# Edge filters as two rounded passes over stacked high and low rows, with shared roots

## The diff under test

The filter product had 65 fp32 rows (64 scaled attributes and the cutoff for the bias). After it, the scaled attributes are written twice side by side, so that one transpose gives 128 rows; ACT copies all of them rounded (`at_s`), and DVE replaces rows 64 to 127 by what rounding lost. The first pass multiplies these by the rounded weights, stacked twice. The second multiplies 64 rounded attribute rows, and three rows for bias times cutoff (parts stored in DRAM, loaded per block by SP), by the weights' low parts. Both passes are in F32R. Further: one root and one reciprocal serve both layer norms of neighbouring blocks; the bias of the feed-forward is put into the stored receiver rows, so that `edge_z` is one addition instead of two operations; in steps 8 to 56 ACT scales all four output rows, DVE none.

```diff
@@ -142,6 +142,7 @@
     cut = sb("cut", [P, B, 2])
+    cut_hi, cut_lo = (rows_f[:, k, :].bitcast(F32R) for k in range(2))
     tyf = sb("tyf", [P, T])
@@ -223,16 +223,21 @@
     def lp(name, shape, dt=F32):
...
-    atc = lp("atc", [P, 2, RBF + 1])
-    atT = lp("atT", [RBF + 1, EB])
+    atc = lp("atc", [P, 2, 2 * RBF])
+    at_s = lp("at_s", [P, EB], F32R)
+    at_b = lp("at_b", [RBF + 3, 2, EB], F32R)
+    wd_s = lp("wd_s", [P, D], F32R)
+    wd_b = lp("wd_b", [RBF + 3, D], F32R)
+    b3, b3_signed = (lp(n, [RBF + 3, D]) for n in ("b3", "b3_signed"))
+    is_low, sign = (lp(n, [P, 1]) for n in ("is_low", "sign"))
     hot = lp("hot", [P, EB], F32R)
...
     est = lp("est", [P, 2, 6])
-    emv = lp("emv", [P, 2, 2])
-    esd1, er1, ess, esd2, er2 = (lp(n, [P, 2]) for n in ("esd1", "er1", "ess", "esd2", "er2"))
+    moments_e = lp("moments_e", [P, 4, 2])
+    deviations_e, inverse_e = (lp(n, [P, 4]) for n in ("deviations_e", "inverse_e"))
     t2 = lp("t2", [P, 2, D])
@@ -438,7 +446,7 @@
     def split(g):
-        return 3 if not relaxed(g + 1) else 2 if g < AFTER + T - B - B // 2 else 1 if g < AFTER + 35 else 0
+        return 4 if not relaxed(g + 1) else 2 if g < AFTER + T - B - B // 2 else 1 if g < AFTER + 35 else 0
@@ -512,7 +520,7 @@
             sp.dma_start(wd[0:RBF, :], w_dist).then_inc(s_w, 16)
-            sp.dma_start(wd[RBF:RBF + 1, :], b_dist.rearrange("(a n) -> a n", a=1)).then_inc(s_w, 16)
+            sp.dma_start(wd[RBF:2 * RBF, :], w_dist).then_inc(s_w, 16)
             sp.dma_start(tab[:], table).then_inc(s_w, 16)
@@ -557,13 +565,18 @@
         def attribute_load(n):
             par = n % 2
-            after(sp, e_atc, 3 * (n - 1))
+            after(sp, e_ah, 2 * (n - 1))
             if n == B - 1:
...
+        def cutoff_load(n):
+            par = n % 2
+            after(sp, e_wdp, n - 1)
+            sp.dma_start(at_b[RBF:RBF + 3, par, :].bitcast(F32), cut_o[:, EB * n:EB * (n + 1)]).then_inc(l_c[par], 16)
+
@@ -628,13 +641,21 @@
                 sp.dma_start(type_rows.rearrange("(t p) -> t p", p=P), ty_rows[:]).then_inc(s_tys, 16)
+                sp.wait_ge(s_tyc, 3)
+                for k, rows in enumerate((cut_hi, cut_lo, cut_hi)):
+                    sp.dma_start(cut_o[k].rearrange("(t p) -> t p", p=P), rows.bitcast(F32)).then_inc(s_tys, 16)
             if g == AFTER + 33:
-                sp.wait_ge(s_tys, 16)
+                sp.wait_ge(s_tys, 16 * 4)
                 type_load(0)
...
                 attention_load(g - AFTER - 33)
+            if g == AFTER + 34:
+                sp.dma_start(b3[RBF:RBF + 3, :], b_dist.rearrange("(a n) -> a n", a=1).to_broadcast([3, D])).then_inc(s_w, 16)
+                sp.wait_ge(s_tys, 16 * 4)
+                cutoff_load(0)
+                cutoff_load(1)
             if g == AFTER + 38:
@@ -651,6 +672,8 @@
         store(G - 1)
+        cutoff_load(2)
+        cutoff_load(3)
         for i in range(2, B):
@@ -660,10 +683,14 @@
             receiver_load(i)
+            if within(i + 2):
+                cutoff_load(i + 2)
             if within(i + 3):
...
             sp.wait_ge(n_out[q], 16 * len(range(q, G, SLOTS)))
+        for par in range(2):
+            sp.wait_ge(e_sc[par], 32 * len(range(par, B, 2)))
@@ -991,6 +1016,7 @@
             pe.transpose(ps[0:T, A, 0:P], tyf[:], ident[:]).then_inc(s_tyt, 1)
+            pe.transpose(ps[0:T, A, P:2 * P], cut[:].rearrange("p b t -> p (b t)"), ident[:]).then_inc(s_tyt, 1)
@@ -1044,10 +1070,11 @@
         def attribute_columns(n):
-            pe.wait_ge(e_atc, 3 * (n + 1))
-            after(pe, e_atT, n)
+            pe.wait_ge(e_ah, 2 * (n + 1))
+            after(pe, e_atT, 2 * n)
+            after(pe, e_al, n)
             for t in range(2):
-                last = pe.transpose(ps[0:RBF + 1, AT, t * P:(t + 1) * P], atc[:, t, :], ident[:])
+                last = pe.transpose(ps[:, AT, t * P:(t + 1) * P], atc[:, t, :], ident[:])
             last.then_inc(e_atp, 1)
@@ -1059,10 +1086,13 @@
         def filters(n):
-            pe.wait_ge(e_atT, n + 1)
+            pe.wait_ge(e_atT, 2 * (n + 1))
+            pe.wait_ge(e_al, n + 1)
+            pe.wait_ge(l_c[n % 2], 16 * (n // 2 + 1))
             after(pe, e_agg, 2 * n)
             for c in range(2):
-                last = mm(bank(WD)[:, c, :], wd[:, c * P:(c + 1) * P], atT[:], start=True, stop=True)
+                mm(bank(WD)[:, c, :], wd_s[:, c * P:(c + 1) * P], at_s[:], start=True, stop=False)
+                last = mm(bank(WD)[:, c, :], wd_b[:, c * P:(c + 1) * P], at_b[:, n % 2, :], start=False, stop=True)
             last.then_inc(e_wdp, 1)
@@ -1089,9 +1119,11 @@
             if g == AFTER + 37:
+                embedding(1)
+            if g == AFTER + 38:
+                pe.wait_ge(s_wdl, 5)
                 filters(0)
                 attribute_columns(1)
-                embedding(1)
             if within(b):
@@ -1210,7 +1242,9 @@
             after(act, e_xdo[par], 16 * (n // 2))
-            act.activation(flat(xdT[:, par]), ps[:, A, :], ACT.Copy).then_inc(e_xdc, 1)
+            for c in range(DC):
+                last = act.activation(xdT[:, par, c, :], bank(A)[:, c, :], ACT.Identity, bias=bff_col[:, c:c + 1])
+            last.then_inc(e_xdc, 1)
             act.wait_ge(e_xsp, n + 1)
@@ -1227,13 +1261,14 @@
             for t in range(2):
-                act.activation(atc[:, t, 0:RBF], at[:, par, t, :], ACT.Copy, scale=cut[:, n, t:t + 1]).then_inc(e_atc, 1)
-            act.activation(atc[:, :, RBF], cut[:, n, 0:2], ACT.Copy).then_inc(e_atc, 1)
+                act.activation(atc[:, t, :].rearrange("p (a r) -> p a r", a=2), at[:, par, t, :].rearrange("p (a r) -> p a r", a=1).to_broadcast([P, 2, RBF]),
+                               ACT.Copy, scale=cut[:, n, t:t + 1]).then_inc(e_ah, 1)
         def attribute_copy(n):
...
             after(act, e_wdp, n)
-            act.activation(atT[:], ps[0:RBF + 1, 5, 0:EB], ACT.Copy).then_inc(e_atT, 1)
+            act.activation(at_s[:], ps[:, 5, 0:EB], ACT.Copy).then_inc(e_atT, 1)
+            act.activation(at_b[0:RBF, n % 2, :], ps[0:RBF, 5, 0:EB], ACT.Copy).then_inc(e_atT, 1)
@@ -1248,13 +1283,18 @@
-        def edge_std1(n):
-            act.wait_ge(e_mv, 2 * (n + 1))
-            after(act, e_r1, n)
-            act.activation(esd1[:], emv[:, :, 1], ACT.Sqrt, bias=eps_col[:]).then_inc(e_s1, 1)
+        def edge_deviations(m):
+            if m == 0:
+                act.wait_ge(e_mom, 1)
+            if within(m):
+                act.wait_ge(e_mv, 2 * (m + 1))
+            if within(m - 1):
+                act.wait_ge(e_ss, m)
+            after(act, e_rs, m)
+            act.activation(deviations_e[:], moments_e[:, :, 1], ACT.Sqrt, bias=eps_col[:]).then_inc(e_sd, 1)
         def edge_z_high(n):
-            act.wait_ge(e_z, 2 * (n + 1))
+            act.wait_ge(e_z, n + 1)
             after(act, e_mixp, n - 1)
@@ -1271,20 +1311,17 @@
         def edge_squares(n):
...
             act.wait_ge(e_y, 2 * (n + 1))
-            after(act, e_s2, n)
+            act.wait_ge(e_sd, n + 1)
             for t in range(2):
-                last = act.activation(ejunk[:, t, :], ye[:, par, t, :], ACT.Square, scale=float(D ** -0.5), accum_out=ess[:, t:t + 1])
+                last = act.activation(ejunk[:, t, :], ye[:, par, t, :], ACT.Square, scale=float(D ** -0.5), accum_out=moments_e[:, 2 + t, 1:2])
             last.then_inc(e_ss, 1)
-            act.wait_ge(e_ss, n + 1)
-            after(act, e_r2, n)
-            act.activation(esd2[:], ess[:], ACT.Sqrt, bias=eps_col[:]).then_inc(e_s2, 1)
         def edge_final(n):
             par = n % 2
-            act.wait_ge(e_r2, n + 1)
+            act.wait_ge(e_rs, n + 2)
             after(act, e_sc[par], 32 * (n // 2))
             for t in range(2):
-                act.activation(oe[:, par, t, :], ye[:, par, t, :], ACT.Copy, scale=er2[:, t:t + 1]).then_inc(e_oe, 1)
+                act.activation(oe[:, par, t, :], ye[:, par, t, :], ACT.Copy, scale=inverse_e[:, 2 + t:3 + t]).then_inc(e_oe, 1)
@@ -1332,13 +1369,18 @@
             if g == AFTER + 28:
-                act.wait_ge(s_tyt, 1)
+                act.wait_ge(s_tyt, 2)
                 act.activation(ty_rows[:], ps[0:T, A, 0:P], ACT.Copy).then_inc(s_tyc, 1)
+                act.activation(cut_hi, ps[0:T, A, P:2 * P], ACT.Copy).then_inc(s_tyc, 1)
             if g == AFTER + 34:
...
                 onehot(0)
+            if g == AFTER + 35:
+                act.activation(wd_s[:], wd[:], ACT.Copy).then_inc(s_tab, 1)
+                act.wait_ge(s_w, 16 * 8)
+                act.activation(wd_b[RBF:RBF + 3, :], b3[RBF:RBF + 3, :], ACT.Copy).then_inc(s_tab, 1)
             if g == AFTER + 36:
@@ -1376,8 +1418,8 @@
                 onehot(i + 2)
-            if within(i - 2):
-                edge_std1(i - 2)
+            if 0 <= i - 2 <= B:
+                edge_deviations(i - 2)
@@ -1549,16 +1591,6 @@
-
-        def final(g):
-            q = g % SLOTS
```

(109 more changed lines are left out.)

## The program it belongs to

```python
x = _layernorm(x + _L0_gnn_ref(x, edge_index, W_qkv, b_qkv, W_ff, b_ff))   # attention over edges
# second layer
cut = 0.5 * (jnp.cos(edge_weight * jnp.pi / CUTOFF) + 1.0)
cut = cut * (edge_weight < CUTOFF)
W = (edge_feats @ W_dist + b_dist) * cut[:, None]      # 64 -> 256 features
msgs = embed_table[node_z][senders] * W
agg = segment_sum(msgs, receivers)
x = _layernorm(x + concatenate([x, agg], 1) @ W_comb + b_comb)
```

## Where the time went without the edit

| | |
|---|---|
| median of 3 runs | 1068.73 us (1066.28 to 1071.12) |
| the profiled execution's own time, and its span | 1064.08 us, 1062.4 us |
| busy share PE, DVE, ACT, POOL | 95%, 88%, 79%, 81% |
| chain that ended last, by engine | PE 88%, DVE 5%, ACT 3% |
| share of that chain on the filter product (L1065) | 4% |

### One profiled run, no edit

The page is one execution under the profiler, slowest core; times in us unless marked ns, Lnnn a source line. Parts: engine busy times, 40 slices in busy tenths (PEclk is TensorE's granted clock), DMA queues, the critical chain, the costliest instruction groups (busy, mean ns, idle before and its releaser), DMA issues.

```text
span 1062.4 us, 26176 instructions
## 1 busy us (share of the span) xinstructions
PE 1014.2 (95%) x7400; PEld 962.1 (91%) x7400; DVE 929.6 (88%) x2648; ACT 839.9 (79%) x2548; POOL 864.4 (81%) x774
## 2 busy tenths in 40 slices
PE   4989999999999999999999899989999999999993
PEld 3879999999999999999988788879999999999993
DVE  6988888888999998989889999769999999999992
ACT  1977777777777777777798999887898888888883
POOL 4688888888888888888699999776888888888884
PEclk9999999999999999999999999999999999999997
DMA  5667778666666666666566667957666666666641
GB/s 166 220 223 245 263 253 284 238 231 223 230 230 237 220 230 228 223 228 231 187 232 220 210 235 258 301 178 195 183 192 195 192 202 196 200 195 201 204 138 43
DMA packets 121385, 227.30 MB, mean 214 GB/s; under 512 B 33697, under 2 KB 61464, under 8 KB 121162
## 3 DMA queue, kind: packets, MB, share of 16 engines
q1 hardware_dynamic: 103994, 189.54, 54.4%
q0 software_dynamic: 17248, 36.08, 10.9%
HBM read 137.84 MB, written 93.59 MB: 218 GB/s over the span
## 4 chain that ended last, share of the span: by engine, by line
PE 88%; DVE 5%; ACT 3%; issue 2%; POOL 1%; DMA 1%; DVEq 0%; ACTq 0%; SPq 0%; POOLq 0%
PE ps L898 11%; PE ps L1026 8%; PE ps L877 7%; PE ps L937 5%; PE ps L938 4%; PE ps L939 4%; PE ps L892 4%; PE ps L893 4%; PE ps L891 4%; PE ps L1065 4%; PE ps L1038 2%; PE ps L1007 2%; PE ps L1037 2%; PE ps L1036 2%; PE ps L1006 2%; PE ps L959 2%
## 5 line engine op out<-in xcount | busy, mean ns | idle before, releaser
L710 POOL TENSOR_TENSOR zin<-xin,bff_row 128x1024 f32<-128x1024 f32 x98 | 233.2, 2381 | 32.2 <-DVE stat L1513 16.0
L1541 DVE SCALAR_TENSOR_TENSOR yn<-ps,r,bc 128x256 f32<-128x256 f32 x391 | 169.0, 473 | 52.1 <-PE ps L893 35.2
L898 PE MATMUL ps<-w_mix,zT 128*128 128x256 f32 x780 | 181.9, 383 | 10.7 <-ACT zT L1153 8.1
L898 PEld LDWEIGHTS ps<-w_mix,zT 128*128 128x128 f32 x780 | 143.9, 191 | 32.0 <-ACT zT L1153 10.9
L1168 ACT ACTIVATE junk<-yn 128x256 f32<-128x256 f32 x391 | 157.7, 416 | 2.2 <-DVE yn L1541 2.2
L1513 DVE BATCH_NORM_STATS2 stat<-zin 128x6 f32<-128x256 f32 x391 | 135.4, 407 | 0.0
L763 POOL DMA_INDIRECT xs<-in_x_dram,idx x98 | 94.2, 961 | 29.6 <-issue 29.6
L751 POOL DMA_INDIRECT ty<-in_node_type_dram,src_i x98 | 96.8, 988 | 26.0 <-issue 25.7
L787 POOL DMA_INDIRECT out_dram<-oe,idx x98 | 98.0, 1000 | 24.1 <-issue 20.3
L891 PE MATMUL ps<-mix_hi,z_hi 128*128 128x256 f32 x392 | 113.9, 291 | 0.0
L757 POOL DMA_INDIRECT xd<-in_x_dram,idx x98 | 94.4, 964 | 23.0 <-issue 22.5
(11 more groups left out here) (227 smaller groups left out, 3561.4 us busy)
## 6 DMA issues: line engine op xcount, KB each, us to landing
xin<-in_x_dram SPq DMA_DIRECT2D x97, 512.0 KB, 3.8
out_dram<-on SPq DMA_DIRECT2D x97, 512.0 KB, 3.3
xd_o<-xdT SPq DMA_DIRECT2D x49, 256.0 KB
v_o<-vT SPq DMA_DIRECT2D x49, 256.0 KB, 2.2
v<-v_o SPq DMA_DIRECT2D x49, 256.0 KB, 2.7
xd<-xd_o SPq DMA_DIRECT2D x49, 256.0 KB, 3.7
abc<-a_o SPq DMA_DIRECT2D x196, 64.0 KB, 2.7
sbc<-same_o SPq DMA_DIRECT2D x49, 128.0 KB, 3.1
```

The source lines that it names most:

```text
L710: pool.tensor_tensor(z, xx, bb, ALU.add).then_inc(n_z, 1)
L898: last = mm(ps[0:np_, half(g, j), (j % 2) * D:(j % 2 + 1) * D], zT[:, g % 2, k, j * P:j * P + np_], w_mix[:, k, :], start=k == 0, stop=k = ...
L1541: last = dve.scalar_tensor_tensor(out=yn[0:np_, q, j * D:(j + 1) * D], in0=ps[0:np_, half(g, j), (j % 2) * D:(j % 2 + 1) * D], scalar=r1[0 ...
```

## Expected

The prediction took PE to set the pace of the last pass, with DVE's work very near the new pace; 1068.7 - 18.6 + 3.6 gave about 1053.7 us, predicted as 1054 us, range 1048 to 1063 us.

## On the chip

Run time went down by 0.88%.

The kernel with the change takes 1056.55 us (median of 4, 1056.22 to 1056.68) against 1067.51 us before (median of 4, 1064.96 to 1071.12). The ratio is 0.9912, with a 95% interval of 0.9892 to 0.9933: faster by 0.7 to 1.1%. In a later comparison the same kernel took 1057.0 us (6 executions, 1054.18 to 1059.08) against 1066.19 us, a ratio of 0.990 (0.9872 to 0.9928). The forecast was 1054 us.

What follows compares the result with a forecast made beforehand.

Steps and rivals of the forecast that it cites:

- The gain is PE's shorter filter product: Last pass: PE sets the pace; four rounded matmuls replacing fp32 ones save 0.38 us a block, 18.6 us over 49 blocks.
- A loss of 0.05 to 0.1 us a block from DVE's load (3 to 4 us): Last pass: DVE, with some 6.3 us of work near the new 6.4 us pace, gives back 3 to 4 us in all.
- The way to a slower kernel: Last pass: DVE's 0.6 us of waits all stay, 6.9 us a block, about 1073 us; slower by over 0.5% had chance 0.06.
- The start and end of the last pass count as nothing: Start and end of the last pass: no gain or loss was counted.
- PE sets the pace in the steps with scores, so I count nothing: Steps with scores: ACT gets more work and DVE less, but PE sets the pace, so no time was counted.
- the 3.6 us set aside for DVE's load: Last pass: the amount added to the forecast sum for DVE giving back 0.05 to 0.1 us a block.
- the two places that had been counted as nothing: The steps with scores, and the start and end of the last pass: both entered the forecast with no time.

## Afterwards

### Why the forecast held, and where its parts did not

In this part PE is TensorE and DVE is VectorE. The kernel went from 1067.5 to 1056.6 us; 1054 were forecast.

**The gain is PE's shorter filter product: right, and shown.** The forecast was that PE sets the pace of the last pass, and that four rounded matmuls (0.12 us apart) in place of four fp32 ones (0.22 us apart) save 0.38 us a block, 18.6 us in all. Measured: from the first filter matmul to the next product 0.86 us became 0.48, and a block went from 6.8 to 6.43 us. From the first to the last mix product of the pass, 322.9 us became 306.0; 46 of the 49 filter products lie in this stretch. With the old filter product put back, and the shared roots, the merged addition of the receiver rows (`edge_z`) and ScalarE's scaling kept, the kernel took 1067.4 us, the same as before the change (ratio 0.9997, 0.9973 to 1.0021), and the mix products spanned 323.8 us. Less work for DVE and ScalarE alone gave nothing but 1.5 us behind the last mix product.

**A loss of 0.05 to 0.1 us a block from DVE's load (3 to 4 us): wrong size, it is zero.** DVE's work came out as forecast, 6.25 us a block against 6.3, and ScalarE's as well, about even (6.05 us, then 5.9), but PE kept its pace of 6.43. The way to a slower kernel, that DVE's 0.6 us of waits a block would all stay, did not come about either: DVE stood idle for 0.2 us a block. The reserve is thin, though. With the bias added in edge_z by DVE in two operations of 0.47 us, instead of in ScalarE's copies, the profiled execution ran 0.17 us a block slower (314.4 us for 306.0), with DVE busy 97.5%. So the cuts in DVE's work gain nothing by themselves; in that one trace they kept DVE out of the way of PE's gain. The merged addition takes 0.67 us where the two took 0.93, and the new subtraction costs 0.43.

**"The start and end of the last pass count as nothing": wrong by 3 us at the start.** The sync engine issues the cutoff rows of block 2 behind the last stores of the node pass, at 721.7 us, 12 us after their buffer had come free. PE stood 8.7 us before the filters of block 2, where it had stood 3.9. That this cost 3.0 us and not 4.8 comes in part from the filter products of blocks 1 and 2, which took 1.6 us against 3.6. With a third buffer, so that the load went out early, this stretch was 2.9 us shorter and the kernel took 1052.7 us; 4.9 us of waiting for DVE stayed. A wait of 1.0 us for the one-hot rows appeared one step ahead. The end was 1.5 us shorter.

**"PE sets the pace in the steps with scores, so I count nothing": the step that failed, by 4.4 us in the trace.** PE does set the pace of these steps, at 9.2 us, but a handful of DVE's cast and mask operations lie on its chain, and how long they take depends on where GpSimd's work falls. In the trace of the change GpSimd's addition of 2.4 us ran 0.8 to 2.3 us ahead of PE's transposes of the same step. The cast and two masks met it and took 2.1 to 2.5 us instead of 0.6 and 1.1. PE waited 0.8 to 1.2 us behind each. Another part came near 85 us: after a wait of 2.7 us PE's granted clock was 0.72 from 85 to 91 us, against 1.00 before the change. The kernel before had its low clock one step earlier (0.73 from 72.6 to 78 us), and its next wait was 1.0 us. Behind this the change lay 1.8 us further back. But the stage doesn't need that part to be slow: in a second trace of the change the low clock came early, as before the change, and the stage took 452.4 us all the same, all of the loss from the cast at 283 us on. Holding the addition until PE's transposes were done brought the stage to 447.6 us and the kernel to 1051.9 us, against 1057.0 for the change on the same chip; this shows the cause of this loss.

The Trainium skill, in "SBUF — State Buffer", section "Who interferes with whom", says that a DVE instruction with two SBUF inputs, or one in a two-port mode, which a cast can enter, contends with GpSimd for a shared pair of ports, and that the one that comes second "fully blocks". The traces agree in the main: the mask with two inputs ended 0.97 us behind the addition's end, and the mask in the form that also sums up (one input) took 1.13 us in the middle of another addition (started 398.56 us, the addition 397.65 to 400.06 us).

**What stays open.** Which part of the change moved GpSimd against PE is not settled. Neither ScalarE's scaling of the fourth row nor its two biased copies is needed for it: with either undone the profiled stage still took 453.3 and 452.5 us. But with the scaling undone two executions without a trace took 1050.0 and 1052.3 us, so the collision may not be there every time. With the old filters back the stage took 447.8, though that product runs after these steps. The margin is some tenths of a microsecond: with the third buffer, an edit that acts later, the cast escaped (0.62 us) and other operations were hit (453.2 us). The kernel before had executions about 5 us longer too (1070.2 to 1070.6, beside 1063.2 to 1065.8 us), and none of those has a trace. That the longer ones are the same collision is a guess. The clock after the wait near 600 us (0.60 for 4 us in the trace of the change, 1.00 before) is another 1.5 us that no experiment separates; all seven traces with any part of the change have this drop, also the one with the old filters, and the one trace before has not.

**The sum.** The forecast was -18.6 + 3.6 = -15 us. The traces have -18.4 in the last pass, +3.0 where it begins, +7.5 ahead of that, together -7.9 us between the two profiled executions. The medians differ by 11.0 us, and by 9.2 in the second comparison; the kernel before scatters by 6 us, so a single trace of it is no better than that. That the total came within 3 us of the forecast is in part luck: the 3.6 us set aside for DVE's load were not lost there, and made up for a part of the losses in the two places that had been counted as nothing.

### What to carry to other kernels

When one engine is busy all the time in a stage, the distance between starts of its instructions gives the gain there within a few per cent; the other engines need only stay below the new pace, and should be summed with every added operation. What a change costs lies elsewhere: in the first blocks of the pass, where a new small load stands behind stores in the order of one engine's program, and in unchanged stages, where two engines can keep the offset they start with (GpSimd's addition stayed within 0.4 us of PE's transposes for 20 steps of 9.2 us). Compare the traces stage by stage at the same instructions, and if an operation doubles its time, look at what another engine does in that moment.

### What the runs showed that I had not expected

- A wait of 0.6 us, once, kept GpSimd's additions clear of DVE's masks between 100 and 500 us and took 5 us off the kernel (1057.0 to 1051.9).
- A cast that alone takes 0.62 us took 3.46 us although it started 0.57 us ahead of GpSimd's addition; GpSimd was then in the gather in front of that addition. The cast ended 0.5 us behind the addition, so having started first did not spare it. A gather does not always do this: with the third buffer the cast began at 283.03 us inside the same gather (282.88 to 283.83) and took 0.62 us.
- After equal waits of PE (3.43 us) the granted clock fell in one kernel (0.60 for 4 us) and not in the other, so the price of such a wait differed by about 1.5 us. In the second trace of the change the clock stood at 0.50 (1.2 GHz) from 598.9 to 605.7 us, and PE's node products fell back by 2.9 us.
